# PSUM divided anew: scores of one head to a bank, three job banks, a bank for running sums, and another order on all queues

## What was changed

- PSUM: a buffer for `scores` is one bank with one head, so that a sequence has 16 of them, and 16 exponentials of 128x512 in place of 8 of 128x1024. The job banks are three. The eighth bank holds a row of ones and the running sum of the recurrence.
- VectorE's scans read their ones from that bank; the scan of `info` writes its sum there, and the addition of the decayed start follows at once, half by half.
- The experts' part takes other banks for its up product.
- The order of the pieces on all queues, and the stages of many pieces: queries and keys are projected in stage 0 (before 1) and the queries are loaded in stage 1 (before 2), while keys are stored in 1 and loaded in 2 as before; the maxima's transposition is in stage 2 (before 3).

```diff
 STAGE_NAMES = [
-    "ld_x y",
-    "st_k st_q k q sk1 sk2 sq1 sq2 a_k a_q ck0 ck1 cq0 cq1 g_k g_q",
-    "ld_k ld_q v ms0 ms1 ms2 ms3 ms4 ms5 ms6 ms7 ms8 ms9 ms10 ms11 ms12 ms13 ms14 vlin rm0 rm1 rm2 rm3 rm4 "
-    "rm5 rm6 rm7 rm8 rm9 rm10 rm11 rm12 rm13 rm14",
-    "ld_mx ms15 mt st0 st1 st2 pv0 st3 st4 st5 st6 pv1 st7 pv2 rm15 mxs mxr exp0 exp1 exp2 ov0 exp3 exp4 exp5 "
-    "ov1 exp6 ov2 g_v",
-    "ld_res pv3 tr0 tr1 aro wo i norm0 norm1 resid exp7 ov3 a_at a_i g_o",
-    "st_x1 f h x1 gsum gsum1 gsum2 info cum hm hs a_f ln a_x1 dec gates",
-    "lg hid hf lgc top a_hid aex",
-    "rank ranks places scat"]
+    "ld_x q k y a_q",
+    "st_q st_k ld_q v sq1 sk1 vlin sq2 sk2 a_k cq0 cq1 ck0 ck1 g_q g_k",
+    "ld_k ms0 ms1 ms2 ms3 ms4 ms5 ms6 ms7 ms8 ms9 ms10 ms11 ms12 ms13 ms14 ms15 mt rm0 rm1 rm2 rm3 rm4 rm5 "
+    "rm6 rm7 rm8 rm9 rm10 rm11 rm12 rm13 rm14 rm15 mxs mxr g_v",
+    "ld_mx st0 st1 st2 st3 st4 st5 st6 pv0 st7 st8 st9 st10 st11 pv1 st12 st13 st14 st15 exp0 exp1 exp2 exp3 "
+    "exp4 exp5 exp6 exp7 exp8 ov0 exp9 exp10 exp11 ov1 exp12 exp13 exp14",
+    "ld_res pv2 pv3 tr0 tr1 aro wo i f norm0 norm1 resid exp15 ov2 ov3 a_at a_i g_o",
+    "h x1 gsum gsum1 gsum2 cum info hm h0 h1 a_f ln dec a_x1 gates",
+    "st_x1 lg hid rank lgc top ranks places a_hid aex",
+    "scat"]
 STAGES = {name: stage for stage, names in enumerate(STAGE_NAMES) for name in names.split()}
...
+JOB_BANKS = 3
 V_STEPS = 14
 
 
-JOBS = ["f", "k", "v", "q", "mt", "pv3", None, "tr0", "tr1", "rank", "h", "lg", "pv0", "hid", "aro", "x1",
-        "wo", "pv1", "pv2", "i"]
+JOBS = ["lg", "pv2", "pv3", None, "hid", "tr0", "tr1", None, "pv0", "h", "v", "aro", "pv1", "x1", "wo", "q",
+        "rank", "i", "f", "mt", "k"]
...
-        ps_st = [ctx.enter_context(nc.psum_tensor(f"ps_st{i}", [P, 2, 2, NT], F32)) for i in range(2)]
+        ps_st = [ctx.enter_context(nc.psum_tensor(f"ps_st{i}", [P, 2, NT], F32)) for i in range(2)]
         ps_sm = [ctx.enter_context(nc.psum_tensor(f"ps_sm{i}", [P, 2, NT], F32)) for i in range(2)]
-        ps_job = [ctx.enter_context(nc.psum_tensor(f"ps_job{i}", [P, 512], F32)) for i in range(2)]
-        bank = {name: ps_job[n % 2] for n, name in enumerate(JOBS)}
+        ps_job = [ctx.enter_context(nc.psum_tensor(f"ps_job{i}", [P, 512], F32)) for i in range(JOB_BANKS)]
+        bank = {name: ps_job[n % JOB_BANKS] for n, name in enumerate(JOBS)}
+        ps_scan = ctx.enter_context(nc.psum_tensor("ps_scan", [P, 2, NT], F32))
+        sums, ones_scan = ps_scan[:, 0], ps_scan[:, 1]
...
             at = JOBS.index(job)
-            for n in range(at - 2, at - 2 * len(JOBS), -2):
+            for n in range(at - JOB_BANKS, at - 2 * len(JOBS), -JOB_BANKS):
...
-        ps_g = [t[:, 0].rearrange("p a t -> p (a t)") for t in ps_st]
-        ps_u = [t[:, 1].rearrange("p a t -> p (a t)") for t in ps_st]
+        ps_g = [t[:].rearrange("p a t -> p (a t)") for t in ps_st]
+        ps_u = [ps_job[2][:], ps_scan[:].rearrange("p a t -> p (a t)")]
...
                 n = s.batch
+                load_keys(n("ld_k"))
+                load_max(n("ld_mx"))
+                store_x1(n("st_x1"))
+                load_residual(n("ld_res"))
                 load_x(n("ld_x"))
-                load_residual(n("ld_res"))
-                load_keys(n("ld_k"))
+                store_queries(n("st_q"))
+                store_keys(n("st_k"))
                 load_queries(n("ld_q"))
-                load_max(n("ld_mx"))
-                store_keys(n("st_k"))
-                store_queries(n("st_q"))
-                store_x1(n("st_x1"))
...
+                rope_q(n("g_q"))
+                rope_k(n("g_k"))
+                normal_gates(n("gates"))
                 rope_values(n("g_v"))
-                rope_k(n("g_k"))
-                rope_q(n("g_q"))
-                normal_gates(n("gates"))
                 rope_outputs(n("g_o"))
                 scatter(n("scat"))
...
-            def exp(s, u):
+            def exp(s, h):
                 if s.there:
-                    act.wait_ge(pe_st.sem, pe_st.of(s, u + 1))
-
-                    if u >= 4:
-                        act.wait_ge(pe_pv.sem, pe_pv.of(s, (u - 4) // 2 + 1))
+                    act.wait_ge(pe_st.sem, pe_st.of(s, h + 1))
+
+                    if h >= 8:
+                        act.wait_ge(pe_pv.sem, pe_pv.of(s, (h - 8) // 4 + 1))
                     else:
                         if s.has(1):
-                            act.wait_ge(pe_pv.sem, pe_pv.of(s.back(1), 3 + u // 2))
-                    at = 2 * u % 8
-                    act.activation(probs[:, at:at + 2], ps_st[u % 2][:], ACT.Exp, scale=SCALE).then_inc(a_exp.sem, 1)
+                            act.wait_ge(pe_pv.sem, pe_pv.of(s.back(1), 3 + h // 4))
+                    act.activation(probs[:, h % 8], ps_st[h % 2][:], ACT.Exp, scale=SCALE).then_inc(a_exp.sem, 1)
...
                 forget(n("a_f"))
+                exp(n("exp15"), 15)
                 key(n("a_k"))
-                exp(n("exp7"), 7)
-                query(n("a_q"))
-                scaled_inputs(n("y"))
-                high_part(n("ck0"), k_rope, k_split, g_k, k_stored, a_k0)
+                outputs(n("ov2"), 2)
                 outputs(n("ov3"), 3)
                 exp(n("exp0"), 0)
+                high_part(n("cq0"), q_rope, q_split, g_q, q_stored, a_q0)
                 exp(n("exp1"), 1)
+                exp(n("exp2"), 2)
+                hidden_rows(n("a_hid"))
+                exp(n("exp3"), 3)
+                exp(n("exp4"), 4)
+                exp(n("exp5"), 5)
+                exp(n("exp6"), 6)
+                retention(n("ln"))
+                exp(n("exp7"), 7)
+                middle_part(n("cq1"), q_rest, q_split, v_q1, a_q1)
+                exp(n("exp8"), 8)
+                high_part(n("ck0"), k_rope, k_split, g_k, k_stored, a_k0)
+                outputs(n("ov0"), 0)
+                exp(n("exp9"), 9)
+                exp(n("exp10"), 10)
                 middle_part(n("ck1"), k_rest, k_split, v_k1, a_k1)
-                retention(n("ln"))
-                exp(n("exp2"), 2)
-                outputs(n("ov0"), 0)
-                high_part(n("cq0"), q_rope, q_split, g_q, q_stored, a_q0)
-                exp(n("exp3"), 3)
-                hidden_rows(n("a_hid"))
                 turned_outputs(n("a_at"))
-                exp(n("exp4"), 4)
-                middle_part(n("cq1"), q_rest, q_split, v_q1, a_q1)
+                exp(n("exp11"), 11)
+                outputs(n("ov1"), 1)
+                scaled_inputs(n("y"))
+                decays(n("dec"))
+                exp(n("exp12"), 12)
                 residual_rows(n("a_x1"))
-                exp(n("exp5"), 5)
-                decays(n("dec"))
-                outputs(n("ov1"), 1)
-                exp(n("exp6"), 6)
-                outputs(n("ov2"), 2)
+                exp(n("exp13"), 13)
+                query(n("a_q"))
+                exp(n("exp14"), 14)
                 shares(n("aex"))
                 admit(n("a_i"))
...
-                        last = v.tensor_tensor_scan(lc[:, k, 1:NT + 1], ones_row[:], lr[:, k], 0.0, ALU.mult, ALU.add)
+                        last = v.tensor_tensor_scan(lc[:, k, 1:NT + 1], ones_scan, lr[:, k], 0.0, ALU.mult, ALU.add)
...
-            def cumulate_info(d):
+            def hidden(d, k):
                 if d.there:
                     v.wait_ge(v_scaled.sem, v_scaled.of(d))
                     if d.has(1):
                         v.wait_ge(pe["lg"].sem, pe["lg"].of(d.back(1)))
                         v.wait_ge(pe["hid"].sem, pe["hid"].of(d.back(1)))
-                    for k in range(2):
-                        v.tensor_tensor_scan(hid[:, k], ones_row[:], info[:, k], 0.0, ALU.mult, ALU.add
-                        ).then_inc(v_hsum.sem, 1)
-
-            def add_decayed(d):
-                if d.there:
-                    v.wait_ge(v_hsum.sem, v_hsum.of(d))
-                    for k in range(2):
-                        last = v.scalar_tensor_tensor(out=hid[:, k], in0=decay[:, k],
-                                                      scalar=cond_sb[:, k, bass.ds(d.index, 1)], in1=hid[:, k],
-                                                      op0=ALU.mult, op1=ALU.add)
-                    last.then_inc(v_hid.sem, 1)
+                    v.tensor_tensor_scan(sums, ones_scan, info[:, k], 0.0, ALU.mult, ALU.add).then_inc(v_hsum.sem, 1)
+                    v.wait_ge(v_hsum.sem, v_hsum.of(d, k + 1))
+                    v.scalar_tensor_tensor(out=hid[:, k], in0=decay[:, k], scalar=cond_sb[:, k, bass.ds(d.index, 1)],
+                                           in1=sums, op0=ALU.mult, op1=ALU.add).then_inc(v_hid.sem, 1)
...
-                add_decayed(n("hf"))
-                row_max(n("rm15"), 15)
-                split_maxima(n("mxs"))
                 gate_sum(n("gsum"))
-                take_values(n("vlin"))
                 reciprocal(n("gsum1"), 0)
-                max_rows(n("mxr"))
```

(148 more changed lines are left out.)

## The computation

```python
def attention(x):                          # x scaled by its gate
    q, k, v = rope(proj(Wq, bq)), rope(proj(Wk, bk)), rope(proj(Wv, bv))
    scores = einsum('bhqd,bhkd->bhqk', q, k) / sqrt(16)
    out = rope_back(einsum('bhqk,bhkd->bhqd', softmax(scores), v))
    return out @ Wo.T + bo

x = x + attention(x * (1 + gate))

def recurrence(x):
    f, i = sigmoid(x @ Wf.T + bf), sigmoid(x @ Wi.T + bi)
    s = f + i + EPS
    lc = cumsum(log(f / s + EPS))          # over time
    info = i / s * (x @ Wh.T + bh)
    scaling = exp(lc[-1] - shifted(lc))
    return cumsum(scaling * info) + exp(lc) * cond

h = recurrence(x)
w, e = top2(softmax(h @ gate_w)); w = w / sum(w)
return x + sum(w * (silu(h @ Wg[e]) * (h @ Wu[e])) @ Wd[e])
```

## Where the time went without the edit

| what | value |
|---|---|
| profiled execution, its own time | 1974.03 us |
| its span | 1972.2 us |
| busy over the span: PE, DVE, ACT, POOL | 1703.6, 1239.5, 954.8, 970.0 us |
| busy in the 200 us from 600 to 800: PE, DVE, ACT, POOL | 177.65, 170.97, 149.56, 143.45 us |
| busy in the 100 us from 1100 to 1200: PE, DVE | 35.48, 70.43 us |
| busy PE in the 670 us from 1300 to 1970 | 643.77 us |
| granted TensorE clock from 600 to 800, in parts of full | 0.98 |

### Its profile

How to read it: one execution, slowest core, us unless ns; L and a number is a source line. 1 busy time by engine, 2 the same in 40 slices (tenths; PEclk the granted TensorE clock), 3 DMA queues, 4 the chain that set the end, 5 groups by cost and what they waited for, 6 DMA issues and landing times.

```text
span 1972.2 us, 38423 instructions
## 1 busy us (share of the span) xinstructions
PE 1703.6 (86%) x10528; PEld 1289.0 (65%) x10529; DVE 1239.5 (63%) x2770; ACT 954.8 (48%) x1546; POOL 970.0 (49%) x849
## 2 busy tenths in 40 slices
PE   3788788899888989898988725999999999999998
PEld 2366566666666666666666514777777777777776
DVE  3567688888888889888888575333333333333333
ACT  2367576768676768676767734111111111111111
POOL 4354666767676767677775462222222222222222
PEclk8789899999999999999999857999999999999999
DMA  5536445454545454544545402222322232223222
GB/s 159 113 89 158 104 122 107 102 125 117 109 99 127 107 120 120 106 123 103 127 95 148 155 34 53 48 49 49 49 48 48 49 49 48 49 49 49 47 49 41
DMA packets 138334, 174.80 MB, mean 89 GB/s; under 512 B 15024, under 2 KB 125872, under 8 KB 130224
## 3 DMA queue, kind: packets, MB, share of 16 engines
q1 hardware_dynamic: 112560, 138.56, 29.2%
q0 software_dynamic: 25728, 35.67, 10.4%
HBM read 103.05 MB, written 70.59 MB: 88 GB/s over the span
## 4 chain that ended last, share of the span: by engine, by line
PE 44%; DMA 10%; issue 8%; ACT 7%; SPq 5%; DVE 5%; POOL 0%; ACTq 0%; POOLq 0%; DVEq 0%
PE ps_job L1523 13%; PE ps_st L1492 10%; PE ps_st L1506 9%; DMA scores_mem<-q_parts 9%; PE ps_sm L1501 3%; SPq L493 3%; PE ps_sm L1364 2%; PE ps_job L1329 2%; PE ps_sm L1515 2%; ACT att_mem L741 1%; PE ps_job L1301 1%; PE ps_st L1347 1%; DVE mid_mem L938 1%; DVE stage_mem L938 1%; DVE mx L968 1%
## 5 line engine op out<-in xcount | busy, mean ns | idle before, releaser
L701 POOL DMA_INDIRECT out_rows<-ysb,xb x136 | 212.0, 1559 | 564.6 <-DVE ysb L1266 532.7
L968 DVE TENSOR_REDUCE mx<-ps_sm 128x2 f32<-128x512 f32 x512 | 332.1, 680 | 121.2 <-PE ps_sm L1364 120.0
L924 ACT COPY gu_T<-ps_sm 128x512 f32<-128x512 f32 x136 | 79.9, 587 | 606.8 <-PE ps_sm L1501 606.8
L1244 DVE CAST xb_T<-ps_sm 128x256 fp32r<-128x256 f32 x136 | 57.7, 424 | 409.9 <-PE ps_sm L1515 409.9
L741 ACT ACTIVATE att_mem<-ps_st 128x1024 f32<-128x1024 f32 x256 | 262.6, 1039 | 87.7 <-PE ps_st L1347 87.0
L1364 PE MATMUL ps_sm<-scores_mem 96*128 96x256 bf16 x1024 | 193.5, 294 | 117.9 <-DMA scores_mem<-q_parts 99.3
L1523 PE MATMUL ps_job<-wd_all,gu_T 128*128 x1088 | 266.6, 388 | 22.0 <-issue 20.5
L1523 PEld LDWEIGHTS ps_job<-wd_all,gu_T 128*128 128x128 f32 x1088 | 195.7, 190 | 62.5 <-issue 39.9
L1492 PE MATMUL ps_st<-wg_high,xb_T 128*128 x544 | 215.7, 437 | 12.4 <-issue 11.4
L1364 PEld LDWEIGHTS ps_sm<-scores_mem 96*128 96x128 bf16 x1024 | 90.0, 102 | 200.7 <-issue 67.4
L586 POOL TENSOR_TENSOR mid_mem<-stage_mem 128x512 f32<-128x512 f32 x64 | 81.0, 1266 | 253.8 <-ACT stage_mem L728 249.7
(11 more groups left out here) (154 smaller groups left out, 3320.6 us busy)
## 6 DMA issues: line engine op xcount, KB each, us to landing
scores_mem<-k_parts SPq DMA_DIRECT2D x192, 128.0 KB, 5.4
xb<-sorted_rows SPq DMA_DIRECT2D x136, 136.0 KB, 2.1
k_parts<-stage_mem SPq DMA_DIRECT2D x32, 384.0 KB, 2.8
q_parts<-stage_mem SPq DMA_DIRECT2D x32, 384.0 KB, 2.8
scores_mem<-q_parts SPq DMA_DIRECT2D x32, 384.0 KB, 8.1
stage_mem<-in_xT SPq DMA_DIRECT2D x32, 256.0 KB, 4.1
scores_mem<-q_parts SPq DMA_DIRECT2D x32, 256.0 KB, 8.7
mid_mem<-in_xT SPq DMA_DIRECT2D x32, 256.0 KB, 4.8
```

What stands on the lines that cost most here:

```text
L701: pool.indirect_dma_start(out=out, out_offset=bass.IndirectOffsetOnAxis(ap=xb[:, n.par, ROW_ID:ROW_ID + 1].bitcast(U32), axis=0), in_=ysb[ ...
L968: v.tensor_reduce(mx[:, :, h], ps_sm[h % 2][:], AX.X, ALU.max).then_inc(v_max.sem, 1)
```

## A guess before measuring

TensorE was taken to bound the step, busy about 28.5 of 32.07 us; about 1 us a step of its named waits would go over 30 full steps, 1981 - 30 = 1951 us, range 1905 to 2005 us.

## Measured

Slower: a run takes 0.85% more time than it did.

The changed kernel took 1996.85 us, the median of 8 runs (1987.22 to 2004.34); the kernel before took 1978.59 us beside it (8 runs). The ratio is 1.0085, with a 95% interval of 1.0058 to 1.0112: slower by about 0.85%. The profiled execution took 1987.22 us, the shortest of the eight; its span is 1985.4 us against 1972.2 us, and the mean granted TensorE clock is 0.926 against 0.947.

The account below looks back on a forecast made before the run.

Parts of the forecast that it names:

- forecast mechanism: In the steady part, TensorE's named waits of 3.4 us a step shrink by about 1 us, over 30 full steps.
- TensorE bounds the step: Steady part: TensorE is busy about 28.5 us of a 32.07 us step, so its idle 3.5 us can be won.
- the wait for the loads of queries and keys: TensorE's steady-part wait, 2.3 us a step before; some 1 to 1.5 us of it was to stay.
- The late release: Query buffer freed only after the last scores of the sequence two before, about 10 us of TensorE work before next first scores.
- the strongest way to the other side: Late query-buffer release adds 1.5 us a step of TensorE wait, ending at about 2025 us; slower of any kind had chance 0.25.
- the key loads first in SyncE's list: Key load issued ahead of the x and x1 transfers, to shorten the chain from last split to landed loads; no separate size.
- The sum: Of 3.4 us of named TensorE waits, about 1 us a step goes, some 30 us over 30 full steps.
- the wait for evacuations: TensorE's wait for attention outputs to be evacuated, 0.6 us a step, would mostly go with three banks.
- the 16 exponentials: On ScalarE, about 0.62 us each for 8 of 1.039 us; 1.6 us more a step, fitting its idle 8 us.
- VectorE would be brought near its limit: The tighter steady step brings VectorE, busy about 27.4 us a step, near its limit, giving some waits back; no size.
- the drain stays: The pipeline's end after the steady steps, like the experts' part, was to keep its time.
- the full steps alone count: The whole gain was counted over 30 full steps, some 30 us at about 1 us each.

## Looking back

### Why the prediction was wrong

It forecast 1951 us, faster; measured were 1996.85 us, slower by 0.85%. The main cause of the outcome is that the loads of queries and keys start late: their buffer is free only when the last scores of the sequence two before are made, and the new order does these behind the query projection, some 8.5 us of TensorE work ahead of the first scores of the next step. TensorE then waits 3.7 us a step in place of 2.3 us, and runs at 1.2 GHz for some 3 to 6.5 of the 7 us after the wait. Shown by one move: with the last two score products ahead of the query projection, and all else of the change kept, the kernel took 1954.77 us, 0.9859 of the kernel before, in place of 1.0085. That is 2.2% for about 1.8 us of earlier release. It is nearly the forecast time, but not the forecast mechanism: 1.8 us a step of waiting stays there, and 0.7 of the 1.2 us a step gained on the changed kernel is shorter busy time for the same products, not less waiting.

- That TensorE bounds the step and that its idle time is what can be won: right. The changed kernel's TensorE is busy for 176.75 of the 200 us from 600 to 800 us, against 177.65 before.
- That 1 to 1.5 us a step of the wait for the loads of queries and keys would be left: wrong, and the step that failed. It is 3.7 us, against 2.3 us before. The late release was seen, and set against about 10 us of work ahead of the next first scores; that work is 8.5 us (630.88 to 639.4), and the time for the loads was set too low: the last query load's 8.47 us from before was taken, where the last key load lands about 11.9 us after the first issue, and the maxima and with them the next first scores come at 12.5 us (630.88 to 643.35). Before, it took as long to the first product for the maxima (624.99 to 637.30), with 0.8 MB of x1 and x transfers issued ahead of the loads in place of behind them.
- That a wait of 1.5 us a step more than before would end at about 2025 us, named as the strongest way to the other side: the wait grew by nearly that, 1.4 us, but the other waits of 1.1 us went, and the time was 1996.85 us.
- That the key loads first in SyncE's list would shorten the chain: they did go out without x in front, but not sooner, as SyncE stood 3.8 us a step waiting for the last scores.
- The sum: the parts named as going (0.8 to 1.3 us of the loads' wait and 0.6 us for evacuations) come to 1.4 to 1.9 us a step; about 1 us was counted, with some given back to VectorE. And 32.07 us is one step; the average before is 32.77 us.
- That the wait for evacuations (0.6 us a step) would mostly go with three banks: right, no such row is left, and that for row maxima (0.5 us a step) is gone as well. About 1.1 us were won there and 1.4 us lost to the loads.
- The clock: the prediction had no term for it. From 400 to 1000 us the granted clock was 0.91 to 0.93, against 0.97 to 0.98 before. After each of the changed kernel's 18 waits for loads it fell for part of the next 7 us, before after 9 of 18 (0.67 and 0.88 in the mean), an estimate of 1.5 us of full-speed work a step. TensorE's busy time a step still stayed the same, 29.3 us against 29.2, so that what made up for the slower clock isn't shown.
- That the 16 exponentials would cost ScalarE little: right. They were to take 0.62 us each and take 603 ns, and no product of TensorE waits for ScalarE.
- That VectorE would be brought near its limit: not here, it is busy for 161.76 of 200 us. With three of six key loads left out it was 184.91 us, and then TensorE waited 2.1 us a step for GpSimd's outputs instead; the kernel took 0.9789 of the time before and the old order with the same loads left out 0.9667. So the new order as it stands isn't the better one even with fewer loads.
- That the drain stays: wrong. It got 6.1 us shorter as a whole, and could have got shorter still. The load of the experts' up weights, which follows the stage of the values, went out a step earlier, ahead of a sequence's maxima, and these took 17.05 us to land. With that load a step later the kernel took 1979.76 us, ratio 0.998, 1.0% less: as much as the whole slowdown. It and the late release are two separate losses, as with the earlier release alone the maxima still took 17.3 us to land in the drain; the kernel with both mended was not run.
- That the full steps alone count: filling the pipeline (first to tenth store of keys) took 9.4 us more, of which nothing was foreseen. With the earlier release it took 285.4 us, again as before (286.8 us), so that this, too, goes with the loads. The steady steps have only 0.2 us each of the loss.

The loss in the steady part divides into both wait and clock: of the 1.2 us a step that the earlier release won back, about 0.5 us is less idle time of TensorE and 0.7 us is shorter busy time for the same products. What stays open: why the wait grew to 4.8 us when the maxima were loaded from ScalarE's queue, and where some 7 of the 17 us lie that the later load of the up weights won.

### What to carry to other kernels

When loads take a buffer that an earlier piece of work frees, the distance in the order between the last reader of the old content and the first reader of the new one has to hold the whole transfer, here some 12 us from the first issue for 1.5 MB; count it in work of the engine that waits, and try first to move independent products to just behind the release. A reordering also moves what is tied to stages, such as the load of the next part's weights: look at what such a load now stands in front of. Before a wait is thought to be worth its length, look at the clock after it and at the next wait it covers.

### What the runs showed of the hardware

- A load of 8 KB took 1.8 us when little else was under way, 6.9 us (median) behind 1.5 MB in the same queue, 7.7 us beside them in a queue of its own, and 17.05 us behind 4 MB and the key loads.
- An idle of 3.95 us on TensorE was followed by 6 us at 1.2 GHz, and the same products that then took 6.05 us took 3.54 us at 2.4 GHz. The length of an idle alone didn't decide: 2.65 us left the clock at 1.00 over the next 7 us, while 2.28 us and, in another kernel, 1.94 us were followed by 0.76.
- VectorE's row maxima took 684 ns each where VectorE was busy for 184.91 of 200 us, and 688 ns where it was for 161.76.
- 1.5 MB in nine loads, of queries and keys, took about 12 us (11.6, 11.9 and 12.1) from the first issue to the last landing, whether 0.8 MB of other transfers were issued behind them (the first two) or ahead.
